# Where the transposed queries and keys of a local attention go in PSUM, and in what order the steps of a merged kernel run

### What is the reference?

```python
xn = layernorm(x)
# s: attention with 8 query heads and one shared key and value head, over all 1024 rows
q, k = l2norm(xn_g @ Wq), l2norm(xn_g @ Wk)
s = layernorm(softmax(16 * q @ k.T) @ v @ Wout)
# f: two layers of local attention and an MLP
for l in range(2):
    h = shift_token(x)
    q, k, v = split(h @ wqkv[l])                 # 8 heads of 64
    q, k = rotary(l2norm(q) * qs, l2norm(k) * ks)
    x = x + local_attention(q, k, v) @ wo[l]     # windows of 64, each sees itself and the one before
    h = layernorm(shift_token(x)) * g + b
    a, g = split(h @ w1[l] + b1[l])
    x = x + (a * gelu(g)) @ w2[l] + b2[l]
```

### What does the change do?

`T` now writes the bank of psX that its own unit was projected into, and `copyqk` reads it there. So the next projection into that bank waits until the copies are done (`f_qkT`), not until the norm has read it (`f_unit`), and so does `shift`. The waits for psY to be free move from `T` to `scores` and `rowscores`. SCHEDULE is a new order of the same steps, of which its start and its end are shown.

```diff
 SCHEDULE = ...
-    scale.0 scalecopy.0 xstats.0 xroot.0 xnorm.0 turnx.0 lanes.0 early.0 project.0 raw.0 fill.2 fill.2
-    project.1 projectv.0 square.0 raw.1 square.1 xstats.1 table.0 xroot.1 sine.0 lengths.0 cosine.0 rotate.0
...
-    gate.8 values.8 values.9 down.2 take.8 take.9 output.5 store.2 ascores.31 ogain.0 residual.5 shift.3
-    mstats.3 mroot.3 mnorm.3 aexp.30 aexp.31 geluready.1 geluready.2 avalues.30 avalues.31 sums.3 divide.3
-    otanh.0 turnh.3 copyh.3 up.9 gelu.9 up.10 up.11 gelu.10 gelu.11 alinear.1 gate.9 gate.10 gate.11 ystats.1
-    down.3 yroot.1 oput.0 ynorm.1 store.3 ogain.1 otanh.1 oput.1 geluready.3
+    fill.2 xstats.0 xroot.0 xnorm.0 turnx.0 early.0 expready.1 lanes.0 scale.0 scalecopy.0 project.0 square.0
+    xstats.1 table.0 fill.2 lengths.0 project.1 xroot.1 raw.0 cosine.0 square.1 sine.0 root.0 raw.1 expready.2
...
+    gelu.8 gate.8 values.9 take.8 down.2 take.9 aexp.30 output.5 store.2 ogain.0 residual.5 ascores.31 shift.3
+    avalues.30 aexp.31 avalues.31 mstats.3 mroot.3 sums.3 mnorm.3 turnh.3 divide.3 otanh.0 copyh.3 up.9 up.10 gelu.9
+    gate.9 gelu.10 up.11 gelu.11 gate.10 alinear.1 gate.11 ystats.1 down.3 oput.0 expready.0 geluready.1 geluready.0
+    geluready.2 yroot.1 ynorm.1 store.3 otanh.1 ogain.1 oput.1

 copyqk (ScalarE)
-                        k_ps, pairs = heads(psY[:, u % 2, :], PAIRS), slice(0, PAIRS)
+                        k_ps, pairs = heads(psX[:, u % 2, :], PAIRS), slice(0, PAIRS)
...
-                        q_ps, k_ps = (heads(psY[:, u % 2, k * INNER // 2:(k + 1) * INNER // 2], 2) for k in range(2))
+                        q_ps, k_ps = (heads(psX[:, u % 2, k * INNER // 2:(k + 1) * INNER // 2], 2) for k in range(2))

 project (TensorE)
-                    need(pe, f_unit, u - 1)
+                    need(pe, f_qkT, u - 1)

 T (TensorE)
                     pe.wait_ge(f_unit, u + 1)
-                    if u < 2:
-                        pe.wait_ge(scales_copied, u + 1)
-                    if u - 2 == ROW_UNIT:
-                        pe.wait_ge(r_residual, 1)
-                    elif u >= 2:
-                        pe.wait_ge(f_taken, taken_before(u))
                     for k in range(PAIRS):
-                        final = PE.transpose(psY[:, u % 2, k * P:(k + 1) * P], rqk[:, u % 2, k * P:(k + 1) * P], ident)
+                        final = PE.transpose(psX[:, u % 2, k * P:(k + 1) * P], rqk[:, u % 2, k * P:(k + 1) * P], ident)

 scores (TensorE)
                     pe.wait_ge(f_qkT, 2 * u + 2 if u < TILES else 2 * u + 3)
+                    if u == 0:
+                        pe.wait_ge(scales_copied, DEPTH)
+                    elif u == TILES:
+                        pe.wait_ge(r_residual, 1)
+                    need(pe, f_taken, 2 * u)

 rowscores (TensorE)
                     pe.wait_ge(f_qkT, ROW_UNIT + 1)
+                    pe.wait_ge(f_taken, 2 * TILES - 1)

 shift (TensorE)
                     units = (6, 9, 11, 11)[u]
-                    pe.wait_ge(f_unit, units)
+                    pe.wait_ge(f_qkT, units)
```

More of the change, by code:

```diff
@@ L13 @@
 SCHEDULE = [(step.split(".")[0], int(step.split(".")[1])) for step in """
-    scale.0 scalecopy.0 xstats.0 xroot.0 xnorm.0 turnx.0 lanes.0 early.0 project.0 raw.0 fill.2 fill.2
-    project.1 projectv.0 square.0 raw.1 square.1 xstats.1 table.0 xroot.1 sine.0 lengths.0 cosine.0 rotate.0
-    xnorm.1 lengths.1 root.0 turnx.1 scale.1 lanes.1 norm.0 sine.1 keep.0 acopy.0 fill.1 fill.1 T.0 early.1
-    acopy.1 project.2 copyqk.0 scalecopy.1 raw.2 square.2 root.1 xstats.2 cosine.1 rotate.1 norm.1 xroot.2
@@ L18 @@
[L18 to L52, removed]
@@ new lines @@
+    xstats.1 table.0 fill.2 lengths.0 project.1 xroot.1 raw.0 cosine.0 square.1 sine.0 root.0 raw.1 expready.2
+    xnorm.1 projectv.0 keep.0 turnx.1 early.1 lengths.1 rotate.0 acopy.0 cosine.1 norm.0 scale.1 fill.1 fill.1
+    sine.1 lanes.1 root.1 T.0 fill.2 projectv.1 copyqk.0 project.2 scalecopy.1 xstats.2 xroot.2 acopy.1 q.0 keep.1
+    raw.2 table.1 rotate.1 norm.1 T.1 xnorm.2 square.2 cosine.2 lengths.2 copyqk.1 bound.0 aturn.2 qsq.0 qlen.0
+    scores.0 maximum.0 sine.2 project.3 acopy.2 exp.0 raw.3 kv.0 square.3 rotate.2 root.2 maximum.1 norm.2 T.2
@@ new lines @@
+    weights.0 lengths.3 cosine.3 exp.1 table.2 sine.3 rotate.3 root.3 qroot.0 fill.2 weights.1 fill.1 copyqk.2
+    fill.3 ksq.0 norm.3 probs.0 project.4 klen.0 probs.1 copyprobs.0 T.3 vcopy.0 square.4 copyprobs.1 qunit.0
+    copyqk.3 values.0 raw.4 take.0 values.1 take.1 qhigh.0 kroot.0 project.5 raw.5 cosine.4 kunit.0 square.5 khigh.0
+    scores.1 qlow.0 qT.0 maximum.2 exp.2 maximum.3 lengths.4 qTcopy.0 fill.4 output.0 klow.0 residual.0 kT.0
+    weights.2 cosine.5 exp.3 kTcopy.0 kTcopy.1 projectv.2 probs.2 copyprobs.2 lengths.5 q.1 nroot.0 weights.3
@@ new lines @@
+    probs.3 table.3 sine.4 sine.5 ascores.0 ascores.1 copyprobs.3 rotate.4 root.4 root.5 norm.4 rotate.5 norm.5
+    qsq.1 keep.2 values.2 values.3 take.2 take.3 T.4 aexp.0 kvals.0 qlen.1 aexp.1 fill.1 T.5 output.1 ascores.2
+    qroot.1 copyqk.4 residual.1 add.1 ascores.3 copyqk.5 aexp.2 qunit.1 shift.0 mstats.0 mroot.0 aexp.3 qhigh.1
+    ascores.4 aexp.4 ascores.5 scores.2 qlow.1 mnorm.0 aexp.5 ascores.6 aexp.6 ascores.7 turnh.0 aexp.7 copyh.0 qT.1
+    add.7 ascores.8 up.0 gelu.0 maximum.4 maximum.5 ascores.9 qTcopy.1 up.1 gate.0 up.2 avalues.0 avalues.1
@@ new lines @@
+    avalues.2 add.2 add.3 avalues.3 avalues.4 avalues.5 gelu.1 gate.1 avalues.6 add.4 gelu.2 add.5 avalues.7 join.0
+    sums.0 exp.4 gate.2 down.0 weights.4 aexp.8 aexp.9 add.9 store.0 ascores.10 ascores.11 aexp.10 aexp.11 add.10
+    turnx.2 early.2 probs.4 ascores.12 aexp.12 lanes.2 project.6 divide.0 copyprobs.4 raw.6 square.6 ascores.13
+    table.4 lengths.6 aexp.13 sine.6 project.7 cosine.6 square.7 ascores.14 aexp.14 ascores.15 values.4 exp.5
+    avalues.8 avalues.9 raw.7 avalues.10 lengths.7 rotate.6 root.6 norm.6 root.7 avalues.11 aexp.15 weights.5 sine.7
@@ new lines @@
+    T.6 copyqk.6 ascores.16 ascores.17 add.11 cosine.7 rotate.7 aexp.16 aexp.17 probs.5 copyprobs.5 project.8 raw.8
+    sine.8 ascores.18 square.8 norm.7 lengths.8 root.8 cosine.8 rotate.8 norm.8 ascores.19 values.5 avalues.12
+    aexp.18 avalues.13 take.4 aexp.19 add.12 avalues.14 take.5 rowscores.0 rowmax.0 T.7 output.2 T.8 rowexp.0
+    ascores.20 residual.2 projectv.3 rowweights.0 copyqk.7 add.13 copyqk.8 shift.1 add.15 mstats.1 ascores.21
+    aexp.20 ascores.22 rowturn.0 mroot.1 keep.3 join.1 avalues.15 rowcopy.0 aexp.21 aexp.22 rowvalues.0 sums.1
@@ new lines @@
+    rowtake.0 mnorm.1 add.17 turnh.1 divide.1 copyh.1 rowoutput.0 up.3 gelu.3 up.4 projectv.4 rowresidual.0
+    ascores.23 gate.3 up.5 scores.3 gelu.4 keep.4 gelu.5 gate.4 gate.5 down.1 add.18 add.19 add.20 add.21 alinear.0
+    geluready.3 store.1 turnx.3 maximum.6 lanes.3 ystats.0 aexp.23 early.3 ascores.24 ascores.25 project.9
+    project.10 maximum.7 avalues.16 avalues.17 avalues.18 avalues.19 avalues.20 avalues.21 exp.6 square.9 weights.6
+    avalues.22 exp.7 yroot.0 raw.9 probs.6 table.5 sine.9 ynorm.0 square.10 lengths.9 weights.7 probs.7 root.9
@@ new lines @@
+    cosine.9 raw.10 add.23 aexp.24 join.2 avalues.23 sums.2 copyprobs.6 copyprobs.7 values.6 values.7 sine.10
+    aexp.25 lengths.10 ascores.26 root.10 take.6 cosine.10 aexp.26 projectv.5 keep.5 rotate.9 norm.9 T.9 ascores.27
+    copyqk.9 ascores.28 rotate.10 norm.10 T.10 take.7 aexp.27 copyqk.10 divide.2 output.4 residual.4 scores.4
+    ascores.29 shift.2 aexp.28 aexp.29 maximum.8 avalues.24 avalues.25 avalues.26 mstats.2 avalues.27 mroot.2 exp.8
+    add.25 avalues.28 maximum.9 mnorm.2 turnh.2 avalues.29 exp.9 weights.8 weights.9 add.26 probs.8 copyh.2 add.27
@@ new lines @@
+    up.6 add.28 gelu.6 copyprobs.8 up.7 gate.6 probs.9 gelu.7 gate.7 ascores.30 copyprobs.9 up.8 add.29 values.8
+    gelu.8 gate.8 values.9 take.8 down.2 take.9 aexp.30 output.5 store.2 ogain.0 residual.5 ascores.31 shift.3
+    avalues.30 aexp.31 avalues.31 mstats.3 mroot.3 sums.3 mnorm.3 turnh.3 divide.3 otanh.0 copyh.3 up.9 up.10 gelu.9
+    gate.9 gelu.10 up.11 gelu.11 gate.10 alinear.1 gate.11 ystats.1 down.3 oput.0 expready.0 geluready.1 geluready.0
+    geluready.2 yroot.1 ynorm.1 store.3 otanh.1 ogain.1 oput.1
@@ L370, in head_of @@
             return 2 * i + v % 2
-        def taken_before(u):
-            return (2 * TILES if u == ROW_UNIT else 2 * output_of(tile_of(u))) - 1 + u % 2
         TURNS = ((0, 0, FRONT * P), (0, FRONT * P, OWN * P), (1, 0, 2 * P), (1, 2 * P, P))
```

### Where does the old version spend its time?

One profiled execution on the slowest core, in us unless ns is written; L12 is line 12 of the kernel. 1 busy time (PEld: TensorE's weight loads), 2 busy tenths in 40 slices (PEclk: granted clock), 3 DMA queues, 4 the chain that ended last, 5 costly groups with the idle time before them and its releaser, 6 DMA issues.

```text
span 123.9 us, 2938 instructions; the slowest of 8 cores (121.1 to 123.9 us)
## 1 busy us (share of the span) xinstructions
PE 115.0 (93%) x990; PEld 72.1 (58%) x990; DVE 87.5 (71%) x206; ACT 90.8 (73%) x243; POOL 80.3 (65%) x89
## 2 busy tenths in 40 slices
PE   6979999999989999999999999999999999999840
PEld 2332354675766685657367657757566866686630
DVE  1432789999898938155799896359999958235872
ACT  4033368799999998989996736698976939989501
POOL 5224885899759676997299995959999871401010
PEclk9999999999999999999999999999999999999998
DMA  2798999740000030000000003003000100000000
GB/s 66 145 263 253 226 273 305 270 109 3 0 5 0 0 87 5 0 0 0 0 5 0 0 3 87 3 3 90 0 0 0 34 14 0 0 8 0 0 20 22
DMA packets 4994, 7.12 MB, mean 57 GB/s; under 512 B 690, under 2 KB 2866, under 8 KB 4980
## 3 DMA queue, kind: packets, MB, share of 16 engines
q1 hardware_dynamic: 4980, 6.94, 21.0%
HBM read 5.37 MB, written 0.13 MB: 44 GB/s over the span
## 4 chain that ended last, share of the span: by engine, by line
PE 79%; issue 7%; ACT 7%; DVE 4%; POOLq 0%; POOL 0%; ACTq 0%; DVEq 0%
PE psS L1018 11%; PE psV L1034 11%; PE psX L1094 6%; PE psZ L1010 4%; PE psY L1121 4%; PE psX L1240 4%; PE psZ L1110 4%; PE psS L956 4%; PE psY L1161 3%; PE psZ L1172 3%; PE psY L1141 3%; PE psX L1250 3%; ACT pr L671 2%; PE psY L1147 2%; PE psX L1090 2%
## 5 line engine op out<-in xcount | busy, mean ns | idle before, releaser
L549 POOL TENSOR_TENSOR pool_sum<-pool_sum,p 128x512 f32<-128x512 f32 x16 | 20.3, 1268 | 4.5 <-ACT p L621 2.8
L621 ACT ACTIVATE p<-psS 128x512 f32<-128x512 f32 x32 | 18.2, 606 | 3.8 <-PE psS L1018 3.7
L514 POOL TENSOR_TENSOR rn<-ss,neg_half 128x8 f32<-128x8 f32 x11 | 18.9, 1725 | 1.3 <-DVE ss L849 1.3
L557 POOL TENSOR_TENSOR rot<-raw,table 128x256 f32<-128x256 f32 x22 | 15.8, 739 | 5.8 <-ACT raw L630 5.5
L1018 PE MATMUL psS<-qT,kT 128*128 128x512 f16 x64 | 17.5, 379 | 0.1
L1034 PE MATMUL psV<-p,a_values 128*64 128x256 f32 x128 | 16.1, 387 | 0.0
L671 ACT ACTIVATE pr<-psY,less 128x128 f32<-128x128 f32 x40 | 14.1, 382 | 1.4 <-DVE less L870 1.4
L1034 PEld LDWEIGHTS psV<-p,a_values 128*64 128x64 f32 x128 | 8.5, 136 | 5.5 <-issue 2.1
L630 ACT ACTIVATE raw<-psX 128x512 f32<-128x512 f32 x11 | 6.7, 608 | 5.0 <-PE psX L1092 4.6
L849 DVE TENSOR_REDUCE ss<-sq 128x8 f32<-128x512 f32 x11 | 7.5, 680 | 3.7 <-ACT sq L635 3.6
L927 DVE SCALAR_TENSOR_TENSOR gT<-psX,vec,gT 128x128 f32<-128x128 f32 (+3 forms) x11 | 4.1, 384 | 7.6 <-ACT gT L711 7.6
(11 more groups left out here) (189 smaller groups left out, 292.7 us busy)
## 6 DMA issues: line engine op xcount, KB each, us to landing
v_mix<-v_own SPq DMA_DIRECT2D x11, 128.0 KB, 2.3
wqkv_sb<-in_wqkv SPq DMA_DIRECT2D x3, 256.0 KB, 5.6
wqkv_sb<-in_wqkv SPq DMA_DIRECT2D x1, 768.0 KB, 11.8
w_sb<-in_w SPq DMA_DIRECT2D x1, 682.0 KB, 8.5
wo_sb<-in_wo SPq DMA_DIRECT2D x2, 256.0 KB, 8.2
w_sb<-in_w SPq DMA_DIRECT2D x1, 384.0 KB, 9.4
x_in<-in_x SPq DMA_DIRECT2D x2, 128.0 KB, 3.7
rope<-in_rope SPq DMA_DIRECT2D x2, 128.0 KB, 5.9
```

The costliest lines, as they stand in the source:

```text
L514: pool.tensor_tensor(dst, src, neg_half[:, 0:src.shape[1]], ALU.pow).then_inc(roots_done, 1)
L549: pool.tensor_tensor(pool_sum[:, :], before_it, p32[:, u % RING, :], ALU.add).then_inc(a_pool_added, 1)
L557: final = pool.tensor_tensor(dst[:, :, :, a:a + hd], src[:, :, :, c:c + hd], sines[:, :, :, a:a + hd], ALU.mult)
L621: act.activation(p32[:, u % RING, :], psS[:, u % 2, :], ACT.Exp, scale=ATT_SCALE).then_inc(a_exps, 1)
```

### What were the times without the change?

| | us |
|---|---|
| median of 3 runs | 125.66 |
| span of the profiled execution (slowest core; the cores span 121.1 to 123.9) | 123.9 |
| TensorE busy | 115.0 (93%) |
| ScalarE busy | 90.8 (73%) |
| VectorE busy | 87.5 (71%) |
| GpSimd busy | 80.3 (65%) |
| start of the first transposes of x (L1068) | 7.56 |
| start of the first projection (L1090) | 9.03 |
| start of the last tanh (L716) | 120.88 |
| granted clock of TensorE, mean of the core | 0.996 |

### What was expected?

TensorE, busiest at 93%, was taken to set the end, with ScalarE nearly full from 30 to 40 us. Sum: 125.7 - 1.0 (start) - 0.4 (middle) + 0.3 (tail), about 124.5 us, range 122.9 to 126.3.

### Did it help?

The edit cost 3.9% of the run time.

The changed kernel takes 131.07 us (median of 4 runs, 129.83 to 131.94) against 125.63 us (125.54 to 125.75): a ratio of 1.039, with a 95% interval of 1.033 to 1.046. It is slower by 5.4 us where 1.2 us less was forecast. The ratios leave out executions that lie over 1.5% above the fastest of their kernel or have the cores of one die at a lower clock (here the one of 131.94 us; the other three have a median of 130.39).

A forecast was written before the change was run, and what follows sets the result against it.

The forecast's parts named there:

- the middle: Between start and tail: transposes freed from an earlier tile's take, longer bank holding mostly hidden behind projections; net 0 to -0.5 us.
- The held bank: psX bank held over transposes and two copies, 1 to 1.4 us longer per unit; if projections stall, 126.6 us.
- The start: Transposes go before the scales' spread: first projection some 0.5 us earlier, second 1.0 to 1.4; perhaps 1.0 us survives.
- The tail: Gelu table load moves to the last MLP's first Gelu, two loads added before the last tanh; 0.3 us not hidden.
- the sign forecast: Whole kernel: faster 0.70, within 0.2% 0.08, slower 0.22.

### Why was the prediction wrong?

The prediction was 124.5 us, faster by 1.2, and the kernel took 131.07 (before, 125.63), slower by 5.4.

**The main cause.** The new order of steps put GpSimd's adds (128x512, SBUF to SBUF, about 1.3 us each) beside `mnorm`, the normalisation that every MLP waits for. Its multiplies that read SBUF waited those adds out: median 314 ns before, 1247 after, while those that read PSUM stayed at 0.33 us. TensorE, whose next step in its order was the transpose of the normalised rows, idled 3.5 us in three waits for them. With GpSimd held until `mnorm` is done, and four late adds until the last `weights`, and nothing else changed, those waits were 0.2 us and the kernel took 125.16 us, 0.9955 of the kernel before (0.9937 to 0.9974): all of the 5.4 us came back. With other adds put beside `mnorm` in that kernel the median span of a core (first to last instruction, without the cores at a mean clock of 0.83) went from 122.6 to 126.7 us; with pows of the same length it was 121.8.

The Trainium skill (SBUF — State Buffer, "SBUF: two separate sides") has it that VectorE and GpSimd share one pair of SBUF ports under an exclusive lock, which VectorE needs in a two-port mode or, against a GpSimd instruction that reads SBUF, with two SBUF inputs, and that whoever comes second waits. The trace agrees: the multiply from SBUF ended with the add, and `weights`, a product of two SBUF tensors, took 1.54 us instead of 0.69 beside one. The page says that a GpSimd instruction holds the pair for its whole length; here a pow of 128x8 that ran for 1.64 us beside the multiply left it at 0.31 us, so for that form the measurement decides.

**How it grew on the slowest core.** In the median over the cores of all runs the span fell from 126.3 us to 122.6 when GpSimd was held, 3.7 us, close to the 3.5 us of waiting. The time is that of the slowest core, and there it was 5.9 us (131.07 to 125.16). In the profile of the changed kernel two things add to it. Behind the 2.0 us wait for the first `mnorm` the granted clock fell on five of the eight cores: on core 7 it was 0.61 over the next window, and four matmuls took 1.91 us instead of 1.07. Cores 1 to 3, which had this alone (they reached the first `mnorm` within 0.3 us of core 4), ended at 127.0 to 127.5 us, against 125.7 on core 4, whose clock stayed full. Core 7 also waited 2.25 us for weights at its start: it reached the first `mnorm` at 48.6 us, 2.8 behind core 4 (45.8), and ended 4.3 behind it (130.0). So 2.8 us of its lag were there before the collision, and 1.5 came with it or behind it. With GpSimd held the eight cores had mean clocks of 0.989 to 1.0, and the longest wait for weights in that profile was 1.0 us.

**The step that failed.** The prediction treated the order of steps as something that moves TensorE's and ScalarE's work. It priced the reordering at its two ends, put the middle at 0 to 0.5 us won, and had no term for VectorE's instructions getting longer; that term was left at nothing without a reason, and it measured 3.5 us of waiting on each of the eight cores. It never asked what the new order puts beside what on GpSimd and VectorE. The two lists, in full in the two kernels, show it: on GpSimd `mroot.0` is followed by `nroot.0` and `table.4` in the old order, and by adds in the new one. The trace of the kernel before had a sign of it as well: one multiply of `mnorm` took 0.71 us there instead of 0.31, beside a product of SBUF tensors on GpSimd of 0.72 us.

**The held bank.** The prediction named as its strongest way to slower that projections would wait for the copies, at 126.6 us. In the changed kernel this wait is 0.5 us, with GpSimd held too, so it was not the cause. That it is hidden is the order's doing: with the new bank and nearly the old order, five projections waited 5.3 us, 1.1 each, and the kernel took 140.03 us. The forecast that most of it would be hidden was right, and so was its size of 1 to 1.4 us a unit. The other 9 us of that kernel stay open: steps were moved in it as well, and the clock was 0.73 from 30 to 40 us on the core read.

**The start.** Forecast: first projection 0.5 us earlier, second 1.0 to 1.4, of which 1.0 us lasts. Over the eight cores the median start of the first projection went from 7.92 to 7.25 us, and of the second from 10.5 to 9.5, so the head start came about as forecast. That was in part luck: the rows behind it were those of core 1, which ran its first matmuls at little more than half rate. The spread of the scales, 2.0 us there, took 1.4 us on core 2, and the four fills 1.04 us instead of 1.89. What failed is that the gain lasts. Core 4 after, against core 2 before, had the first `copyqk` at 15.2 instead of 16.0 us, the first residual at 34.2 instead of 34.4, and the next one at 42.2 against 41.9. The gain was gone before the first MLP, on a stretch in which ScalarE was full (from 30 to 40 us it was busy for 9.9 us before and 10.0 after). Of the 1.0 us that was to last, nothing did between these two cores.

**The tail.** Forecast: 0.3 us for one table load made visible and two added. From the last copy of h to the end it took 8.6 us before (core 2) and 8.7 after (core 4), so 0.1.

**What the change is worth without the collision.** 125.16 against 125.69 us; two of the five runs with GpSimd held took 127.0 us, so the gain of 0.5 us is smaller than their spread. It is in the slowest core alone: the median core is 0.5 us longer (122.6 against 122.1), and the slowest shorter (122.9 in the profile, against 123.9). The slowest cores of the kernel before are the two with the slow first matmuls (1.07 us for three, against 0.63 on core 2), and they reach the first `mnorm` 2.7 us later than core 2; no core of the held kernel's profile has such a start. Why it does not is not shown. Had nothing collided, the sign forecast would have held, with less than half of the 1.2 us; as the median core would have been longer, luck would have had a part in it.

### What carries over to other kernels?

When steps are reordered, list for each new neighbourhood what runs on GpSimd beside VectorE's instructions that have all their inputs in SBUF, above all those that a chain waits for, and keep large SBUF adds of GpSimd away from them; beside instructions that read PSUM they cost nothing here. Look at an instruction's shortest, median and longest time by operand form: 314 to 1247 ns for one form and no change for the form that reads PSUM names the cause at a glance. A control must not sit ahead of work that something waits for: an extra pow on GpSimd in the kernel before left the multiplies at 314 ns and still cost 2 us, and in the second MLP 1.6 us of it followed from two adds that it delayed.

### What did the runs show of the hardware that was not expected?

- An add of 128x512 on GpSimd held up a VectorE multiply of 128x64 from SBUF to SBUF until it ended (1.25 us beside an add of 1.26, 1.02 beside one of 1.04), while a pow of 128x8 (1.64 us) or two of 128x6 (2.74 us) left it at 0.30 to 0.32.
- An add that reads the same SBUF tensor twice took 1.04 us on GpSimd, one of two tensors 1.26 to 1.27.
- One idle stretch of 2.0 us on TensorE was followed by a lower granted clock on some cores and not on others of the same run: core 7 had 0.61 in the window behind it, and cores 1, 2, 3 and 6 fell too, while cores 0, 4 and 5 stayed at 1.00 with the same wait.
- On cores 0 and 1 of the kernel before, the granted clock reads 1.00 in the first 16 us, and yet three projection matmuls took 1.07 us against 0.63 on core 2. The durations show this slow start, the clock column does not.
